# Routing weights by DMA from a DRAM scratch, and the gate weighed one unit ahead

**Profiler page.** One profiled execution on the slowest core, in us unless ns is written; L12 is line 12 of the kernel. 1 busy time (PEld: TensorE's weight loads), 2 busy tenths in 40 slices (PEclk: granted clock), 3 DMA queues, 4 the chain that ended last, 5 costly groups with the idle time before them and its releaser, 6 DMA issues.

```text
span 1156.5 us, 21038 instructions
## 1 busy us (share of the span) xinstructions
PE 1114.5 (96%) x5820; PEld 846.1 (73%) x5820; DVE 810.6 (70%) x1799; ACT 649.0 (56%) x1328; POOL 539.9 (47%) x606
## 2 busy tenths in 40 slices
PE   4999999999999999999999999989999999999998
PEld 3777777787887778778777878756666666666665
DVE  5777777777777677777677777767666576566554
ACT  2566665566665466666456666545555454454443
POOL 4444543544443444443444444246445455454444
PEclk9999999999999999999999999989999999999999
DMA  8000000000000000000000000000000000000000
GB/s 265 2 0 0 0 0 1 1 0 0 0 0 0 0 0 0 0 0 0 0 1 0 0 0 17 3 1 1 10 1 9 10 0 9 0 10 10 1 10 9
DMA packets 12693, 10.73 MB, mean 9 GB/s; under 512 B 2032, under 2 KB 11760, under 8 KB 12272
## 3 DMA queue, kind: packets, MB, share of 16 engines
q1 hardware_dynamic: 12656, 10.28, 2.9%
HBM read 8.18 MB, written 2.10 MB: 9 GB/s over the span
## 4 chain that ended last, share of the span: by engine, by line
PE 83%; DVE 8%; issue 4%; ACT 2%; POOL 1%; DMA 1%; SPq 0%; ACTq 0%; POOLq 0%; DVEq 0%
PE mixed L330 22%; PE scores L330 12%; PE turned L1166 10%; PE turned L330 9%; PE scores L1155 6%; PE scores L1152 6%; PE scores L1156 5%; PE scores L1313 5%; PE project L330 5%; DVE nmax L564 3%; PE scores L1154 1%; ACT probs L939 1%; DVE pT_hl L582 1%; DMA qT<-in_L_attn_Wo_dram 1%; DVE yT L661 1%
## 5 line engine op out<-in xcount | busy, mean ns | idle before, releaser
L330 PE MATMUL mixed<-pT_hl,v_hl 128*128 128x512 f32 (+3 forms) x1152 | 288.4, 367 | 0.9 <-DVE pT_hl L582 0.8
L947 ACT ACTIVATE pT_hl<-turned 128x512 fp32r<-128x512 f32 (+3 forms) x384 | 187.5, 490 | 167.6 <-PE turned L1166 167.6
L494 POOL TENSOR_TENSOR pT_hl<-probs,pT_hl 128x512 fp32r<-128x512 f32 x136 | 175.3, 1289 | 192.3 <-ACT pT_hl L1043 192.3
L423 POOL TENSOR_SCALAR probs<-probs,rtotal 128x512 f32<-128x512 f32 (+6 forms) x224 | 165.5, 743 | 186.1 <-DVE rtotal L569 186.1
L582 DVE TENSOR_TENSOR pT_hl<-turned,pT_hl 128x512 fp32r<-128x512 f32 (+3 forms) x384 | 209.1, 551 | 46.5 <-ACT pT_hl L947 40.7
L564 DVE TENSOR_REDUCE nmax<-scores 128x1 f32<-128x512 f32 (+7 forms) x256 | 192.3, 753 | 68.6 <-PE scores L1156 68.5
L939 ACT ACTIVATE probs<-scores,nmax 128x512 f32<-128x512 f32 (+7 forms) x256 | 189.4, 740 | 81.4 <-DVE nmax L564 81.4
L1166 PE MATMUL turned<-eye,probs 128*128 128x128 f32 x1152 | 189.1, 278 | 6.2 <-DVE probs L575 2.0
L330 PEld LDWEIGHTS mixed<-pT_hl,v_hl 128*128 128x128 f32 x1152 | 178.4, 190 | 22.2 <-DVE pT_hl L582 9.1
L850 DVE SCALAR_TENSOR_TENSOR probs<-scores,b,probs 128x512 f32<-128x512 f32 x128 | 95.9, 749 | 131.2 <-PE scores L330 127.9
L1064 ACT ACTIVATE probs<-turned,b 128x512 f32<-128x512 f32 x136 | 93.5, 687 | 154.8 <-PE turned L330 152.4
(11 more groups left out here) (139 smaller groups left out, 1439.2 us busy)
## 6 DMA issues: line engine op xcount, KB each, us to landing
x<-in_L_attn_x_dram SPq DMA_DIRECT2D x4, 512.0 KB, 7.5
out_dram<-x SPq DMA_DIRECT2D x8, 256.0 KB, 2.3
w<-in_L_ffn_Wg_dram SPq DMA_DIRECT2D x1, 1024.0 KB, 6.8
w<-in_L_ffn_Wu_dram SPq DMA_DIRECT2D x1, 1024.0 KB, 7.1
w<-in_L_ffn_Wd_dram SPq DMA_DIRECT2D x1, 1024.0 KB, 8.8
wq<-in_L_attn_Wq_dram SPq DMA_DIRECT2D x1, 512.0 KB, 5.3
peT<-in_pe_dram SPq DMA_DIRECT2D x1, 512.0 KB, 5.4
qT<-in_L_attn_Wo_dram SPq DMA_DIRECT2D x1, 512.0 KB, 6.6
```

What stands on the lines that cost most here:

```text
L330: mm = pe.matmul(to, left[a], right[c], start=first and n == 0, stop=last and n == 2)
L423: pool.tensor_scalar(probs[:, at], probs[:, at], rtotal[:, i:i + 1], 1.0, ALU.mult, ALU.mult)\
L494: pool.tensor_tensor(act_hl[:, LO, z, :], hf[:, r, :], f32(act_hl[:, HI, z, :]), ALU.subtract)\
L947: act.activation(pT_hl[:, HI, s % RING, at], turned[s % 2][:, at], ACT.Copy).then_inc(p_high, 1)
```

**Old kernel.**

- runs: 1156.68, 1157.84, 1158.96 us (median 1157.84)
- span of the profiled execution: 1156.5 us
- busy share of the span: PE, DVE, ACT, POOL: 96%, 70%, 56%, 47%
- expert stage: first gate matmul, last down group begun: 759.69 us, 1150.29 us
- 860 to 960 us: busy PE, DVE, ACT, POOL; clock: 100.00, 63.81, 50.58, 50.01 us; 1.00
- copy of the routing weights (ACT L1032) begins, two successive tiles: 1002.31 us, 1050.99 us
- shared expert's unit (no `pick`): its gate begins, the next unit's gate begins: 1003.03 us, 1005.12 us
- ACT besides silu and high part: layer norm (L1022), its high part (L1028), weights (L1032), end of a tile (L1069): 0.78, 0.62, 0.58, 0.77 us
- ACT, once in two tiles: sigmoid with a table load before and after: 1.28 + 0.42 + 1.28 us
- ACT, high parts of the expert weights in the first tile (L1036), one unit: 0.51 us
- DMA, 256 KB store and 1024 KB load, issue to landing: 2.3 us, 6.8 to 8.8 us

**Computes.**

```python
h = _layernorm(x) * (1 + cb) + sb
logits = h @ Wr + br
aff = sigmoid(logits)
top_v, top_i = top_k(aff, 8)
top_w = top_v / (sum(top_v) + 1e-09)
w_full[token, top_i] = top_w
shared = (silu(h @ Wg_s + bg_s) * (h @ Wu_s + bu_s)) @ Wd_s + bd_s
gate = silu(einsum('th,ehi->eti', h, Wg) + bg)
up = einsum('th,ehi->eti', h, Wu) + bu
down = einsum('eti,eih->eth', gate * up, Wd) + bd
routed = einsum('te,eth->th', w_full, down)
x = x + gb * (shared + routed)
```

**Modification.** The `pick` matmul is gone. The weights of a tile (32 x 512) are copied from PSUM to SBUF, stored by DMA to a DRAM scratch, and read back with each expert's row repeated over 64 partitions: 8 reads of 512 KB for a tile, in four groups of four units. Silu is written to PSUM, in the buffers that held the weights. VectorE multiplies silu by the weights for unit p + 1 (`weigh_gate`) and then does (up + bias) * weighed gate for unit p (`hidden_of`). The two bias matmuls of the down product become one, with high, high and low parts stacked in 96 rows. The layer norm's statistics and the routing come some units earlier.

```diff
-        gs = probs[:, 0:2 * HALF].rearrange("p (r t) -> p r t", r=2)
-        prod = probs[:, 2 * HALF:4 * HALF].rearrange("p (r t) -> p r t", r=2)
+        gs_last = probs[:, 0:HALF]
+        weighed_gs = probs[:, 2 * HALF:4 * HALF].rearrange("p (r t) -> p r t", r=2)
...
-        weight_ps = [scores[1][:, 0:HALF], scores[1][:, HALF:]]
+        gs_ps = [scores[1][:, 0:HALF], scores[1][:, HALF:]]
...
+            def spread_weights(t):
+
+                sp.wait_ge(row_done, t + 1)
+                sp.dma_start(w_dram[t], w_row[:, t % 2, :]).then_inc(w_stored, 16)
+                sp.wait_ge(w_stored, 16 * (t + 1))
+                halves = w_dram[t].rearrange("(p c) t -> c p t", c=2)
+                for j in range(PAIRS // GROUP):
+                    if t > 0:
+                        sp.wait_ge(weighed, PAIRS * (t - 1) + GROUP * (j + 1))
+                    elif j == 0:
+                        sp.wait_ge(score_mm, BLOCKS * BATCH * HEADS)
+                    elif j == 2:
+                        sp.wait_ge(y_mm, 2 * BATCH)
+                    for c in range(2):
+                        rows = halves[c:c + 1, GROUP * j:GROUP * (j + 1), :].broadcast_to([INNER, GROUP, HALF])
+                        sp.dma_start(spread[j][INNER * c:INNER * (c + 1), :, :], rows).then_inc(spread_in[j], 16)
+
+            def store(t):
                 sp.wait_ge(out_done, t + 1)
-                sp.dma_start(od[:, bass.ds(t * 4, 4), :], x[:, bass.ds(t * 4, 4), :]).then_inc(stored, 16)
+                sp.dma_start(od[:, t * 4:t * 4 + 4, :], x[:, t * 4:t * 4 + 4, :]).then_inc(stored, 16)
+
+            spread_weights(0)
+            for t in range(1, BATCH * TILES):
+                spread_weights(t)
+                store(t - 1)
+            store(BATCH * TILES - 1)
...
+            def weigh_gate(t, p, r):
+
+                j = p // GROUP
+                if p % GROUP == 0:
+                    dve.wait_ge(spread_in[j], 32 * (t + 1))
+                dve.wait_ge(silu_done, t * UNITS + p + 1)
+                dve.tensor_tensor(weighed_gs[:, r, :], gs_ps[r], spread[j][:, p % GROUP, :], ALU.mult)\
+                    .then_inc(weighed, 1)
+
             def hidden_of(t, p, r):
                 g = t * UNITS + p
-                dve.wait_ge(silu_done, g + 1)
                 dve.wait_ge(up_mm, g + 1)
+                dve.wait_ge(act_split, CREDIT + g - 1)
                 if p == PAIRS:
-                    dve.wait_ge(act_split, CREDIT + g - 1)
-                    dve.scalar_tensor_tensor(hf[:, r, :], up_ps[r], b2[:, 1, p:p + 1], gs[:, r, :], ALU.add, ALU.mult)\
-                        .then_inc(hidden, 1)
-                    return
-                dve.scalar_tensor_tensor(prod[:, r, :], up_ps[r], b2[:, 1, p:p + 1], gs[:, r, :], ALU.add, ALU.mult)\
-                    .then_inc(prod_done, 1)
-                dve.wait_ge(act_split, CREDIT + g - 1)
-                dve.wait_ge(prod_done, t * PAIRS + p + 1)
-                dve.tensor_tensor(hf[:, r, :], prod[:, r, :], weight_ps[r], ALU.mult).then_inc(hidden, 1)
+                    dve.wait_ge(silu_done, g + 1)
+                else:
+                    dve.wait_ge(weighed, t * PAIRS + p + 1)
+                gate = gs_last if p == PAIRS else weighed_gs[:, r, :]
+                dve.scalar_tensor_tensor(hf[:, r, :], up_ps[r], b2[:, 1, p:p + 1], gate, ALU.add, ALU.mult)\
+                    .then_inc(hidden, 1)
...
+                    if p + 1 < PAIRS:
+                        weigh_gate(t, p + 1, (u + p + 1) % 2)
+                    elif more and p == PAIRS:
+                        weigh_gate(t + 1, 0, r1)
                     hidden_of(t, p, (u + p) % 2)
                     if p == LAG + 1 and u == 0:
                         gate_of(b)
                     if ahead:
                         if p == 4:
-                            stats2(t + 2, b + 1)
-                            aggregate2(t + 1)
-                        if p == 6:
                             normalise2(t + 2, t + 1, (0, 1))
+                        if p == 5:
+                            normalise2(t + 2, t + 1, (2, 3))
                         if p == 7:
-                            normalise2(t + 2, t + 1, (2, 3))
-                        if p == 9:
                             add_br(t + 2, u)
                         if u == 1:
+                            if p == 9:
+                                top_eight(b + 1)
                             if p == 10:
-                                top_eight(b + 1)
+                                choose(b + 1)
                             if p == 11:
-                                choose(b + 1)
+                                invert(b + 1)
+                                weigh(b + 1, 0)
                             if p == 12:
-                                invert(b + 1)
-                            if p == 13:
-                                weigh(b + 1, 0)
-                            if p == 14:
                                 weigh(b + 1, 1)
-                    if more and p == 15:
+                    if stats and p == 13:
+                        stats2(t + 3, b + 1 + u)
+                        aggregate2(t + 2)
+                    if more and p == 14:
                         split_weight(t + 1, r1)
                 if more:
                     for p in range(LAG + 1):
+                        weigh_gate(t + 1, p + 1, (r1 + p + 1) % 2)
                         hidden_of(t + 1, p, (r1 + p) % 2)
                 add_out(t)
...
+                if not isinstance(t, int) or t > 1:
+                    act.wait_ge(w_stored, 16 * (t - 1))
+                act.activation(w_row[:, r, :], bank[0:EXPERTS, :], ACT.Copy).then_inc(row_done, 1)
+                act.activation(weightT[:, r, :], bank[0:3 * EXPERTS, :], ACT.Copy).then_inc(weight_high, 1)
...
             def silu(t, p, r):
                 g = t * UNITS + p
                 if p >= 2 or not is_first(t):
-                    act.wait_ge(hidden, g - 1)
+                    act.wait_ge(weighed, t * PAIRS + max(p - 1, 0))
                 act.wait_ge(gate_mm, g + 1)
-                act.activation(gs[:, r, :], gate_ps[r][:], ACT.Silu, bias=b2[:, 0, p:p + 1]).then_inc(silu_done, 1)
+                to = gs_last if p == PAIRS else gs_ps[r]
+                act.activation(to, gate_ps[r][:], ACT.Silu, bias=b2[:, 0, p:p + 1]).then_inc(silu_done, 1)
...
-                    if ahead and p == 8:
+                    if ahead and p == 6:
                         modulate2(t + 2, u)
-                    if ahead and u == 1 and p == 10:
+                    if ahead and u == 1 and p == 8:
                         affinity(b + 1)
-                    if more and p == 15:
+                    if more and p == 13:
                         high_weight(t + 1, r1)
...
                 if p == 0:
                     pe.wait_ge(x2_split, t + 1)
-                    pe.wait_ge(weight_split, t + 1)
                 if is_first(t):
                     pe.wait_ge((w_split, w_split_pool)[p % 2], p // 2 + 1)
                 split3(pe, gate_ps[r][:], hl(w3_hl, 0, p), right).then_inc(gate_mm, 1)
                 if p >= 2 or not is_first(t):
                     pe.wait_ge(hidden, g - 1)
-                if p < PAIRS:
-                    pe.matmul(weight_ps[r], pick[:, p, :], weightT[:, q, :], start=True, stop=True)
                 split3(pe, up_ps[r], hl(w3_hl, 1, p), right).then_inc(up_mm, 1)
             def down(t, g, p, q):
                 if p == 0:
                     pe.wait_ge(y2_done, t + 1)
-                    pe.matmul(acc_ps[:], bd_h[:], weightT[:, q, :], start=True, stop=False)
-                    pe.matmul(acc_ps[:], bd_l[:], weightT[:, q, :], start=False, stop=False)
+                    pe.wait_ge(weight_split, t + 1)
+                    pe.matmul(acc_ps[:], bd_hhl[:], weightT[:, q, :], start=True, stop=False)
...
-                    if ahead and p == 8:
+                    if ahead and p == 6:
                         turn_x2(t + 2)
-                    if ahead and p == 9:
+                    if ahead and p == 7:
                         logits(t + 2, q)
-                    if more and p == 14:
+                    if more and p == 13:
                         turn_weights(b + u, q1)
```

More of the change, by code:

```diff
@@ L96 @@
 RING = 3
+GROUP = 4
 LAG = 3
@@ L168, in bass_adaln_attention_moe @@
         br_rows = sb("br_rows", [P, EXPERTS])
-        bd2 = sb("bd2", [2 * EXPERTS, P])
-        bd_h = sb("bd_h", [2 * EXPERTS, P], F32R)
-        bd_l = sb("bd_l", [2 * EXPERTS, P], F32R)
+        bd3 = sb("bd3", [3 * EXPERTS, P])
+        bd_hhl = sb("bd_hhl", [3 * EXPERTS, P], F32R)
         bds = sb("bds", [P, 1])
@@ L181, in bass_adaln_attention_moe @@
         top_inv = sb("top_inv", [P, BLOCKS])
-        weight2 = sb("weight2", [P, BLOCKS, 2 * EXPERTS])
+        weight3 = sb("weight3", [P, BLOCKS, 3 * EXPERTS])
         ln_mod = sb("ln_mod", [P, 2])
@@ L199, in bass_adaln_attention_moe @@
```

(94 more changed lines are left out.)

**Outcome.** The edit cost 2.0% of the run time.

The changed kernel takes 1181.02 us (median of 4 runs, 1179.14 to 1182.44) against 1158.21 us before: a ratio of 1.0197, 95% interval 1.0182 to 1.0211. It is about 23 us slower.

The account below looks back on a forecast made before the run. TensorE bounded the kernel before; a ScalarE-VectorE loop of 2.71 us would now match its unit. Added work of 20, 9, 7, 10 and 2 us, less 29 us back, gave about +19 us: 1177 us, range 1157 to 1198.

Parts of the forecast that it names:

- one serial loop: Experts, ScalarE and VectorE: silu, weighing, hidden and high part run in series within one unit, 2.71 us, what TensorE took before.
- The matmul's worth: Experts, TensorE: the removed weight matmul is worth 0.63 us a unit, up to 80 us over 128 units, none expected to arrive.
- ScalarE's other work, hidden before: Experts: norm, weights and tile end 20 us, sigmoids with table loads 9 us, first tile's weight splits 7 us now add time.
- Two terms: Experts: TensorE's work between units now hidden and a shorter unweighed shared unit, together 29 us back over 8 tiles.
- TensorE's other work in each tile: Experts, TensorE: 3.1 us in each tile beyond the units' matmuls, now hidden and so given back.
- a shorter unit of the shared expert: Shared expert: its unweighed unit may take 0.5 us less in each tile.
- ScalarE's and VectorE's other work: Experts: 20, 9 and 7 us on ScalarE; VectorE's statistics and ScalarE's wait for the turned norm may add 10 us.
- the late first weights: First tile: the first repeated reads of the weights add 2 us.
- The repeated reads: Weights read back from DRAM: the first add 2 us; later ones may come late too, with no size given.
- The way to the other side: Experts: silu into PSUM and handovers take less, the loop runs at 2.4 us, time near 1138 us; faster had chance 0.15.

**Why the prediction was right.**

**What I said, and how it came out.** I forecast 1177 us (1157 to 1198), slower, because the change takes a matmul off the engine that sets the time and at the same time turns work that ran side by side into one serial loop. The kernel took 1181.02 us, 1.97% more than the kernel before.

**The main cause: a loop through two engines that now closes in one unit.** ScalarE does silu(p), high part(p-1), silu(p+1), each in its order; VectorE now weighs gate p before it does hidden(p-1). So silu(p) must end before hidden(p-1) can start, hidden(p-1) before the high part(p-1), and that before silu(p+1). I summed 0.73 + 0.60 + 0.86 + 0.52 = 2.71 us from the kernel before; the trace of the changed kernel has 0.67 + 0.61 + 0.86 + 0.54 = 2.68 us. Before, hidden(p-1) did not need silu(p), and a turn spanned two units. That this order is the cause is shown by exchanging the two VectorE operations and leaving all else: the time fell from 1181.02 to 1100.61 us and the unit from 2.68 to 2.09 us, the length of TensorE's nine matmuls. The order alone costs 80 us; all the rest of the change gains 58 us over the kernel before.

**The matmul's worth: 0.63 us a unit was right, 80 us in all was an upper bound that is not reached.** I had taken the length of the matmul from units with and without it, 2.72 and 2.09 us. Without its weight matmul, but with the old order and no reads, the kernel before took 1104.1 us in one run, 54 us less instead of the 79 of 126 matmuls. TensorE was idle for 20.6 us of that run's expert stage, against 2.1 us before, which accounts for 18.5 of the missing 25; the largest waits were five for the layer norm's rows, 7.9 us together and 1.8 us at the longest. The other 6 or so are not settled.

**ScalarE's other work, hidden before, lengthens the loop: right.** In the changed kernel a sigmoid with its two table loads puts 3.68 us between a high part and the next silu, where 0.54 is usual, so 3.14 us three times (forecast 9 us for three). ScalarE's timeline there (L1083 is the high part, L1097 the sigmoid, L1105 the silu):

```profile
1047.46 0.63 ACT L1083 ACTIVATE pT_hl<-probs 128x512 fp32r<-128x512 f32 x1 [1.57 <-DVE probs L881]
1048.11 1.28 ACT L1097 ACT_TABLE_LOAD   x1
1049.41 0.42 ACT L1097 ACTIVATE peT<-peT 128x256 f32<-128x256 f32 x1
1049.84 1.28 ACT L1105 ACT_TABLE_LOAD   x1
1051.14 0.66 ACT L1105 ACTIVATE scores<-turned,b 128x512 f32<-128x512 f32 x1
```

The Trainium skill gives 1283 ns for a table load ("ScalarE activation tables: per-element evaluation and per-set limits", section "What a function is on this engine"); the trace agrees with 1.28 us. The weight copies add 0.95 us in the same way (high part at 1064.94 us, next silu at 1066.43), the end of a tile 0.66 us, and the first tile's weight splits, of 0.51 us each, lengthen a turn by 0.41 to 0.48 us. In the kernel before these items stood beside a TensorE without idle time (none between 860 and 1060 us) and cost nothing there.

**Two terms were too large, and cancelled; that the forecast came within 4 us is in part luck.** Against the loop's costs I had set 29 us that the change would give back: TensorE's other work in each tile, now hidden, and a shorter unit of the shared expert. The first came from 48.68 us between two tiles of the kernel before, taken from one pair. The mean from tile to tile is 47.43 us, which leaves 47.43 - 16 x 2.72 - 2.09 = 1.8 us of TensorE's other work in a tile, not 3.1. The shared unit was 0.24 to 0.31 us shorter than before (1.78 to 1.85 us from its silu to the next), not 0.5. That makes about 2.1 x 8 = 17 us to give back. The loop gave 0.04 x 128 = 5 us more, and the output of the last tile was 21 us later, so ScalarE's and VectorE's other work and the late first weights come to about 43 us by difference, against the 48 I had summed.

**The repeated reads: rightly a small term.** I had put 2 us for the first and something for late ones. With the reads of the seven later tiles left out the kernel took 1176.41 us, 4.6 us less. VectorE waited 15.1 us for them in seven tile changes, but without them the same seven weighings waited 11.8 us for ScalarE, so most of such a wait replaces one that the loop has anyway.

**The way to the other side.** As the strongest way to a faster kernel I had named a loop of 2.4 us, from silu into PSUM and quicker handovers. Silu into PSUM did come out shorter (0.64 us in the median, against 0.69 into SBUF before), but the handovers were those of the kernel before: 0.03 us from silu's end to VectorE against 0.04, and 0.12 from VectorE's end to the high part against 0.11. What did turn the sign was not a faster loop but an open one.

**What to carry to other kernels.**

When work leaves the engine that sets the time, write down, for each of the others, the order of its instructions and follow one value round: add up start to start along every cycle and divide by the units that it spans. Here "one unit ahead" helped only with the older unit's work done first: the two orders of two VectorE operations were worth 80 us of 1181. Work on an engine that is half busy was free here only while that engine was in no such cycle: the sigmoid with its table loads cost nothing beside a busy TensorE and 3.14 us in the loop.

**What the runs showed of the hardware.**

TensorE's clock was lower after the loop's longest wait, which I had not counted. Behind the sigmoid above TensorE had been idle for 3.48 us; its timeline in the changed kernel:

```profile
1048.89 0.86 PE L336 MATMUL turned<-hT_hl,arena 128*128 128x512 f32 x3
1053.23 1.65 PE L336 MATMUL scores<-hT_hl,arena 128*128 128x512 f32 x3 [3.48 <-DVE probs L881]
1054.68 1.48 PE L336 MATMUL mixed<-pT_hl,arena 128*128 128x512 f32 x3
1055.96 1.07 PE L336 MATMUL turned<-hT_hl,arena 128*128 128x512 f32 x3
1056.87 0.86 PE L336 MATMUL scores<-hT_hl,arena 128*128 128x512 f32 x3
```

and the windows round it:

```profile
1049.00:1053.20 4.20, 0.76 (x4) 0.27 (x2) 1.35 (x2) 2.76 (x4) 0.52 (x1) 0.97 0.00 0
1053.20:1057.00 3.80, 3.77 (x10) 3.00 (x11) 2.10 (x10) 1.81 (x3) 1.55 (x2) 0.58 0.02 6
1057.00:1062.00 5.00, 4.51 (x20) 3.02 (x18) 4.18 (x22) 1.84 (x3) 3.57 (x3) 1.00 0.00 0
```

Two groups of three matmuls took 1.65 and 1.48 us in place of the 0.97 and 0.85 of other units, and the mean granted clock of that stretch was 0.58 of full speed: the lower level, 1.2 GHz, for most of it, and 2.4 GHz after. The Trainium skill, in "TensorE: Matmul & The Clock Gate", section "What's actually happening", knows these two levels and that idleness leads to the lower; the rows agree. The silu behind it then waited for TensorE for 0.53 us, so this stall of ScalarE's was followed by a second, shorter one. The other two sigmoids show the same: TensorE idle for 3.48 and 3.49 us, the same 1.65 and 1.48 us behind it, and a silu that waits 0.37 and 0.52 us.

The 4 MB of repeated reads fill the DMA engines while they run. The window behind one tile's store, and the landing times of the four groups (KB each, median us from issue):

```profile
1014.00:1033.00 19.00, 15.40 (x63) 11.10 (x64) 11.16 (x24) 8.80 (x15) 8.80 (x8) 1.00 0.96 201
```

```profile
kT_hl<-w_rows SPq DMA_DIRECT2D x16, 512.0 KB, 5.9
qT_hl<-w_rows SPq DMA_DIRECT2D x16, 512.0 KB, 9.6
wo_hl<-w_rows SPq DMA_DIRECT2D x16, 512.0 KB, 13.4
arena<-w_rows SPq DMA_DIRECT2D x16, 512.0 KB, 16.6
```

They moved 201 GB/s at a busy share of 0.96, and as the groups are issued 1.3 to 1.4 us apart, each lands some 5 us behind the one ahead (4.6 to 5.1), all within some 21 us of a tile of 50. The operations of the loop were no slower for it: the weighing took 0.69 us in and out of that traffic.
